# A gated convolution's first pass: the reciprocal moved into VectorE's next step, the normalising to the later half of ScalarE's next step

**Trace summary.** One profiled execution on the slowest core, in us unless ns is written; L12 is line 12 of the kernel. 1 busy time (PEld: TensorE's weight loads), 2 busy tenths in 40 slices (PEclk: granted clock), 3 DMA queues, 4 the chain that ended last, 5 costly groups with the idle time before them and its releaser, 6 DMA issues.

```text
span 3639.1 us, 51905 instructions
## 1 busy us (share of the span) xinstructions
PE 3185.3 (88%) x15076; PEld 2013.9 (55%) x15076; DVE 2998.6 (82%) x2610; ACT 2158.5 (59%) x6413; POOL 1414.0 (39%) x1271
## 2 busy tenths in 40 slices
PE   5688998999999999999998995578888888889988
PEld 4566666666666666666666763334444444444444
DVE  6999898998998998998998994167767777777776
ACT  4677676776776776776676772144454444454443
POOL 2676665766666666675666662000000000000000
PEclk8789999999999999999999997789999999999999
DMA  3266666666667667666666665659998999998998
GB/s 111 101 207 212 183 217 219 182 227 214 186 215 213 184 218 216 188 214 209 184 219 211 185 207 160 171 216 358 366 367 344 356 358 357 365 365 346 354 358 325
DMA packets 234135, 899.31 MB, mean 247 GB/s; under 512 B 80407, under 2 KB 144711, under 8 KB 178375
## 3 DMA queue, kind: packets, MB, share of 16 engines
q1 hardware_dynamic: 233847, 896.16, 71.4%
HBM read 575.64 MB, written 320.43 MB: 246 GB/s over the span
## 4 chain that ended last, share of the span: by engine, by line
POOL 28%; issue 25%; PE 19%; DVE 16%; ACT 8%; DMA 2%; SPq 1%; POOLq 1%; DVEq 0%; ACTq 0%
POOL S L660 10%; PE PS L1230 8%; PE PS L1233 8%; POOL S L673 5%; POOL S L669 5%; DVE S L1073 4%; ACT S L816 4%; ACT S L834 3%; POOL S L666 3%; POOL S L688 2%; DVE S L998 2%; POOL S L683 2%; DVE S L419 2%; DVE S L970 2%; DVE S L423 2%
## 5 line engine op out<-in xcount | busy, mean ns | idle before, releaser
L1122 PE MATMUL PS<-S 120*128 120x392 f32 (+3 forms) x2304 | 787.1, 496 | 86.0 <-DMA S<-p_d 85.4
L834 ACT ACTIVATE S<-PS,S 128x1344 f32<-128x1344 f32 (+1 forms) x384 | 455.2, 1219 | 664.4 <-PE PS L1233 660.8
L1147 PE MATMUL PS<-S 128*128 128x224 f32 x3584 | 753.4, 371 | 42.0 <-issue 24.3
L1230 PE MATMUL PS<-S 112*128 112x448 bf16 (+1 forms) x2688 | 678.2, 361 | 83.1 <-ACT S L834 82.3
L1147 PEld LDWEIGHTS PS<-S 128*128 128x128 f32 x3584 | 710.2, 201 | 63.5 <-issue 37.7
L1073 DVE SCALAR_TENSOR_TENSOR S<-S 128x3136 f32<-128x3136 f32 x128 | 445.7, 3482 | 325.6 <-ACT S L834 325.4
L660 POOL TENSOR_TENSOR S<-S 128x2240 f32<-128x2240 f32 x96 | 475.7, 4956 | 609.2 <-DVE S L967 609.0
L1233 PE MATMUL PS<-S 128*128 128x448 bf16 x2688 | 670.6, 358 | 0.0
L1122 PEld LDWEIGHTS PS<-S 120*128 120x128 f32 x2304 | 460.1, 205 | 328.7 <-issue 320.4
L748 ACT ACTIVATE S<-S 128x56 bf16<-128x56 f32 x2048 | 480.3, 238 | 0.0
L970 DVE TENSOR_REDUCE S<-S 128x28 f32<-128x1568 f32 x256 | 444.1, 1775 | 0.0
(11 more groups left out here) (111 smaller groups left out, 3111.0 us busy)
## 6 DMA issues: line engine op xcount, KB each, us to landing
S<-x SPq DMA_DIRECT2D x256, 1568.0 KB, 9.1
out<-S SPq DMA_DIRECT2D x128, 1568.0 KB, 6.3
S<-p_d SPq DMA_DIRECT2D x768, 122.5 KB
p_d<-S SPq DMA_DIRECT2D x16, 3360.0 KB, 10.6
S<-p_d SPq DMA_DIRECT2D x192, 140.0 KB
z_d<-S SPq DMA_DIRECT2D x128, 196.0 KB, 8.9
S<-z_d SPq DMA_DIRECT2D x16, 1568.0 KB, 11.1
p_d<-S SPq DMA_DIRECT2D x16, 1344.0 KB, 14.1
```

The source lines that it names most:

```text
L834: nc.scalar.activation(AB[:, j % 2, 3 * CH * gr:3 * CH * gr + nb * CH].rearrange("p (n c) -> p n c", c=CH), PS[:, bank:bank + nb, 0:CH], A ...
L1122: last = nc.tensor.matmul(dst, band_[:, tap, :], src, start=(number == 0), stop=(number == TAPS - 1), skip_group_check=True)
L1147: ins = nc.tensor.matmul(PS[:, HSUM, 0:HB], IDN, V[:, i % SLOTS, ch * HB:(ch + 1) * HB], start=(ch == 0), stop=(ch == HW // HB - 1))
L1230: nc.tensor.matmul(dst, GT[0:k, j % 2, s, :], SELR[0:k, j % ROWS, cols], start=(s == 0), stop=False)
```

**Starting point.**

| | before |
|---|---|
| median of 3 runs | 3638.82 us |
| the profiled execution, its own time | 3640.87 us |
| its span in the profile | 3639.1 us |
| mean granted TensorE clock | 0.941 |
| PE busy / share of the span | 3185.3 us / 88% |
| DVE | 2998.6 us / 82% |
| ACT | 2158.5 us / 59% |
| POOL | 1414.0 us / 39% |
| normalising a tile, ACT `L766` | 128 times, mean 2990 ns |
| centred square, ACT `L787` | 128 times, mean 2898 ns |
| running maximum over frames, DVE `L958` | 96 times, mean 3432 ns |

**Reference program.**

```python
def _branch(x5, w, g, b, axis):
    y = jnp.moveaxis(x5, axis, 1)
    p = jnp.stack([y.max(axis=1), y.mean(axis=1)], axis=1)
    z = lax.conv_general_dilated(p, w, (1, 1, 1), [(1, 1)] * 3, ...)
    mu = z.mean(); var = ((z - mu) ** 2).mean()
    z = (z - mu) * lax.rsqrt(var + EPS) * g + b
    return x5 * jnp.moveaxis(jax.nn.sigmoid(z), 1, axis)

def _gn(v, G=32, eps=1e-5):          # group norm, no affine part
    g = v.reshape(B_, G, C_ // G, H_, W_)
    m = jnp.mean(g, axis=(2, 3, 4), keepdims=True)
    s = jnp.var(g, axis=(2, 3, 4), keepdims=True)
    return ((g - m) / jnp.sqrt(s + eps)).reshape(v.shape)

# x5 = _gn(x) as (clip, 8, 256, 56, 56)
x = x + 0.25 * (y1 + y2 + y3 + y4)   # branches over channel, frame, height, width
```

**Change tried.** Two things move in the first pass, and nothing is added or removed. VectorE's reciprocal of tile i stood at the end of VectorE's step i; now it stands in step i+1, behind that step's three two-input operations and ahead of the reductions. ScalarE's step i took tile i-1's `NMR` first, then two rows, then normalised tile i-1; now `NMR` stands behind the tenth row and the normalising behind the twelfth, after the centred square of tile i and ahead of the last four rows, the unit's copies and the root of tile i.

```diff
 # ScalarE, step i
                 prior = lagged(i, 1, first, last)
-                if prior:
-                    j1 = (i - 1) % STEPS
-                    act.wait_ge(rm_up, n)
-                    nc.scalar.activation(NMR[:, j1 % 2:j1 % 2 + 1], RM[:, j1 // T, 0, ...], ACT.Copy,
-                                         scale=RM[:, j1 // T, 2, ...]).then_inc(nmr_up, 1)
                 rows(0, 2)
-                if prior:
-                    v = V[:, j1 % SLOTS, :]
-                    act.wait_ge(nmr_up, n)
-                    nc.scalar.activation(v, v, ACT.Identity, scale=RM[:, j1 // T, 2, ...],
-                                         bias=NMR[:, j1 % 2:j1 % 2 + 1]).then_inc(v_up, 1)
                 for e, q, kind, u in late(b, i):
                     unit(e, q, kind, u)
                 rows(2, 5)
...
                     nc.scalar.activation(JUNK, V[:, slot, :], ACT.Square, bias=RM[:, g0, 0, t0:t0 + 1],
                                          accum_out=SQ[:, par:par + 1]).then_inc(squared, 1)
-                rows(8, AROWS)
+                rows(8, 10)
+                if prior:
+                    j1 = (i - 1) % STEPS
+                    act.wait_ge(rm_up, n)
+                    nc.scalar.activation(NMR[:, j1 % 2:j1 % 2 + 1], RM[:, j1 // T, 0, ...], ACT.Copy,
+                                         scale=RM[:, j1 // T, 2, ...]).then_inc(nmr_up, 1)
+                rows(10, 12)
+                if prior:
+                    v = V[:, j1 % SLOTS, :]
+                    act.wait_ge(nmr_up, n)
+                    nc.scalar.activation(v, v, ACT.Identity, scale=RM[:, j1 // T, 2, ...],
+                                         bias=NMR[:, j1 % 2:j1 % 2 + 1]).then_inc(v_up, 1)
+                rows(12, AROWS)
...
 # VectorE, step i
                     nc.vector.tensor_tensor(HT[:, 0:14 * W], HT[:, 0:14 * W], HT[:, 14 * W:28 * W],
                                             ALU.max).then_inc(h_max, 1)
+                if lagged(i, 1, first, last):
+                    j1 = (i - 1) % STEPS
+                    dve.wait_ge(sigma, n)
+                    nc.vector.reciprocal(RM[:, j1 // T, 2, ...], SG[:, j1 % 2:j1 % 2 + 1]).then_inc(rm_up, 1)
+                if tile_here:
                     for e in range(2):
                         nc.vector.tensor_reduce(half_of(pooled(g, 0, t, 1), e), ...)
...
-                if not last:
-                    g0, t0, p0 = i // T, i % T, i % 2
-                    dve.wait_ge(sigma, n + 1)
-                    nc.vector.reciprocal(RM[:, g0, 2, t0:t0 + 1], SG[:, p0:p0 + 1]).then_inc(rm_up, 1)
```

More of the change, by code:

```diff
@@ L755, in step1 @@
                 prior = lagged(i, 1, first, last)
-                if prior:
-                    j1 = (i - 1) % STEPS
-                    act.wait_ge(rm_up, n)
-                    nc.scalar.activation(NMR[:, j1 % 2:j1 % 2 + 1], RM[:, j1 // T, 0, j1 % T:j1 % T + 1], ACT.Copy,
-                                         scale=RM[:, j1 // T, 2, j1 % T:j1 % T + 1]).then_inc(nmr_up, 1)
-                rows(0, 2)
-                if prior:
-                    v = V[:, j1 % SLOTS, :]
-                    act.wait_ge(nmr_up, n)
-                    nc.scalar.activation(v, v, ACT.Identity, scale=RM[:, j1 // T, 2, j1 % T:j1 % T + 1],
-                                         bias=NMR[:, j1 % 2:j1 % 2 + 1]).then_inc(v_up, 1)
+                rows(0, 2)
                 for e, q, kind, u in late(b, i):
@@ L788, in step1 @@
                                          accum_out=SQ[:, par:par + 1]).then_inc(squared, 1)
-                rows(8, AROWS)
+                rows(8, 10)
+                if prior:
+                    j1 = (i - 1) % STEPS
+                    act.wait_ge(rm_up, n)
+                    nc.scalar.activation(NMR[:, j1 % 2:j1 % 2 + 1], RM[:, j1 // T, 0, j1 % T:j1 % T + 1], ACT.Copy,
+                                         scale=RM[:, j1 // T, 2, j1 % T:j1 % T + 1]).then_inc(nmr_up, 1)
+                rows(10, 12)
+                if prior:
+                    v = V[:, j1 % SLOTS, :]
+                    act.wait_ge(nmr_up, n)
+                    nc.scalar.activation(v, v, ACT.Identity, scale=RM[:, j1 // T, 2, j1 % T:j1 % T + 1],
+                                         bias=NMR[:, j1 % 2:j1 % 2 + 1]).then_inc(v_up, 1)
+                rows(12, AROWS)
                 if tile_here and t2 == T - 1:
@@ L968, in step1 @@
                                             ALU.max).then_inc(h_max, 1)
+                if lagged(i, 1, first, last):
+                    j1 = (i - 1) % STEPS
+                    dve.wait_ge(sigma, n)
+                    nc.vector.reciprocal(RM[:, j1 // T, 2, j1 % T:j1 % T + 1], SG[:, j1 % 2:j1 % 2 + 1]).then_inc(rm_up, 1)
+                if tile_here:
                     for e in range(2):
```

**Forecast.** The prediction took TensorE and VectorE together to bound the first pass; two thirds of TensorE's 52.4 us wait, 35 us in 1500, gave 50 us over the pass, so 3589 us, range 3548 to 3638.

**Effect.** Change in run time: -1.5%.

The changed kernel took 3581.74 us, the median of 4 runs (3571.03 to 3588.66), where the kernel before, run beside it, took 3635.81 us: a ratio of 0.9853, 95% interval 0.9832 to 0.9875, or 54 us less. The profiled execution has a span of 3569.2 us, 70 us under that of before; it is the fastest of the four, and the one profiled before lay above its median, so a part of the 70 us is the spread between runs.

A forecast was written before the change was run, and what follows sets the result against it.

The forecast's parts named there:

- The lockstep: First pass: VectorE's reciprocal waits 93.8 us for the root, ScalarE 181.8 us for the reciprocal, TensorE's mean 52.4 us behind.
- TensorE and VectorE bound the pass together: First pass: both about 93% busy in 1500 us, so at most 7% can return, if both lose their waits.
- The sum: First pass: 35 us gained in 1500, 50 us over about 2150 us; VectorE's waits must shrink by as much.
- The two thirds: First pass: share of TensorE's 52.4 us idle time for its mean taken as gained, 35 us in 1500.
- 4 us of VectorE's wait instead of 10 in a round at the change of clip: Round at 1188.67: VectorE, needing the normalised tile, waits some 4 us instead of 10 for the late root.
- The way to the other side: First pass: late normalise costs VectorE 1 us in half of 128 steps, nothing gained, about 3703 us; slower 0.14.
- the waits for p_d would stay: First pass: the 32.3 us of waits for p_d, in the 1500 us stretch, stay as before.
- the ring: Per first-pass step: root, reciprocal, NMR, normalise, copy, mean, square, variance, next root through three engines; some 15 of 17 us.

**Why the prediction was right, and where its sum was not.**

**The main cause.** The kernel is 54 us faster because VectorE, which sets the pace of most of the first pass, stands still less. Its idle time in a stretch of 1500 us fell from 113.7 to 67.1 us with its work unchanged (2998.6 and 2999.7 us in the whole kernel). For one clip of 16 steps that is 113.7 x 272.5 / 1500 = 20.7 us before and 67.1 x 264.0 / 1500 = 11.8 us after, 8.9 us less, while the clip became 8.5 us shorter. Such a sum holds for any engine whose work stays the same; that VectorE is the one that counts is seen from the steps: nine of 16 are as long as before to within 0.1 us, and VectorE has hardly a gap in them, though waits of TensorE went away there.

What went is the wait at the end of VectorE's step, where the reciprocal waited for ScalarE's root: 93.8 us in 1500 before, none after. About half of it came back, since VectorE now waits 47.5 us for the normalised tile. That is the step of tile 2, at the change of clip, where a store of a unit's result (to z_d) holds ScalarE up in both kernels: 8.6 us of waiting before, 7.5 us after. The time was won in the others: tiles 0 and 8, where VectorE's own work is short (13 us) and ScalarE has a 2.8 us copy more ahead of the root, became 1.9 and 1.7 us shorter, and tile 1, where ScalarE stands behind TensorE and TensorE behind the load of a unit's planes (p_d), 1.8 us. About 2 us of the 8.5 us lie in tiles 13 and 14, where VectorE waited for no root and the trace does not show what it waited for.

**Both moves were needed, and together they give more than the sum of each.** With the reciprocal alone moved the kernel took 0.26% more time, with NMR and the normalise alone moved 0.49% less, with both 1.47% less. With the first alone, ScalarE waits for the later reciprocal at the head of its step, and everything behind it comes late: TensorE's mean waited 83.6 us in 1500 for ScalarE's copy, against 52.4 us before. With the second alone, TensorE is freed from ScalarE (3.5 us), but the root, now behind the normalise, still holds VectorE for 77.4 us. With the normalise moved, the reciprocal's place has a dose: at the end of its step 3618.5 us, 1.8 us into the next 3600.3 us, 6 us into it 3581.7 us, with 92.5, 84.0 and 67.1 us of VectorE's idle time in 1500.

**The lockstep, as the prediction saw it: right in its links.** It said that reciprocal, normalise, copy and mean follow each other through three engines, and that the change takes the first two out of TensorE's way. ScalarE's wait for the reciprocal fell from 181.8 to 12.9 us, TensorE's wait for the copy from 52.4 to 3.9 us. To put the copy alone at the head of ScalarE's step, ahead of the normalise, did not help: the kernel took 0.59% more, since TensorE then waited 62.2 us for the square behind the normalise, and ScalarE 399.7 us at the copy. That speaks for a place of the normalise behind both the copy and the square; no run tried it between them with the reciprocal moved.

**TensorE and VectorE bound the pass together: half wrong.** Both were 93% busy, but in most steps VectorE sets the pace. With NMR and the normalise alone moved, TensorE was freed, ran ahead and stood at the loads of x (44.1 us), and these wait for slots that VectorE, among others, gives back (410.2 us of the DMA queue's waits in 1500, ScalarE 103.6).

**The sum was booked on the wrong engine.** It took two thirds of TensorE's 52.4 us wait as the gain, 50 us over the pass, and came close to the 54 us measured, yet not by that account. Nearly the whole wait went (48.5 us of it), and 32.8 us came back as a new wait of TensorE, for x. About two thirds of the old wait (6.8 of 9.8 us in a clip) fell in VectorE's steps of tiles 3 and 11, which are no shorter after. The two thirds had no row behind them either, so that 50 came close to 54 is in part luck. The term that carries the time is VectorE's idle time, which the prediction only asked to allow the gain: 46.6 us less in 1500.

**4 us of VectorE's wait instead of 10 in a round at the change of clip: the gain there was over-sized.** In that round, read from the timelines of the same clip, VectorE waited 10.00 us before and 6.62 us after. The longest wait of five clips was 9.34, 7.47, 7.33, 10.00 and 8.87 us before (mean 8.6), and 6.64, 9.00, 6.65, 6.62 and 8.99 us after (mean 7.6). What was left out is that a unit's copy on ScalarE waits there for a store to z_d: 7.21 us before, just ahead of the root, and 8.09 us after, at the head of the step. The normalise now has that wait ahead of it, so most of VectorE's wait only changed from one for the root to one for the tile.

**The way to the other side did not come.** VectorE does wait for the late normalise, 47.5 us in 1500, but in 10 waits, about two in a clip around its change, and not in every second step. That the waits for p_d would stay was right: 32.3 and 32.9 us.

**How tight the ring was is settled in part.** One more activation of 1.05 us ahead of the copy cost the kernel before about 12 us and the changed one nothing that can be seen, though it is 134 us of ScalarE's time in each. So the order of before was tight only in a few steps, tiles 0, 4 and 8 above all. Which of the waits around the change of clip (p_d, z_d, the loads of x) sets the rest stays open.

**What to carry to other kernels.**

A mean busy share of 93% on two engines does not say which of them sets the pace: take the length of each step of the loop from the trace, and see which steps are the same whatever is changed and which have slack to give back. Where a small result goes from engine to engine once in each step, look at the whole ring: a late consumer has to be moved together with what feeds it, since either move alone only hands the wait to the next engine. And put the instruction that waits behind work that its engine has to do anyway; here 6 us of such work took away a wait that 1.8 us only cut to less than half. Then look where the wait went: half of it came back one link further on, in the step that a store holds up.

**What the hardware showed.**

**TensorE's clock after a wait.** In the changed kernel the 28 matmuls of a tile's sum took 7.80 us behind a wait of 6.13 us, and 5.46 us in the next step with no wait ahead of them:

```profile
1060.81 7.80 PE L1151 MATMUL PS<-S 128*128 128x224 f32 x28 [6.13 <-DMA S<-x]
...
1081.41 5.46 PE L1151 MATMUL PS<-S 128*128 128x224 f32 x28
```

The granted clock was 0.73 of full speed in 1061 to 1069 us, and 1.00 in 1081.4 to 1087 us. So this wait cost more than its length; in the stretch of 1500 us four more waits of 5.55 to 6.49 us for x are each followed by a sum of 7.14 to 8.28 us. The Trainium skill, TensorE: Matmul & The Clock Gate, Part 1, tells of a gate with two levels, 1.2 and 2.4 GHz, set by how busy the engine has been; this trace agrees as far as it goes: 0.73 is the mean of a stretch that would hold both levels, and 1.00 is the upper one throughout. The changed kernel shows less TensorE work for the same matmuls, 3150.6 against 3185.3 us, at a mean granted clock of 0.948 against 0.941; most of that is in the units' matmuls (758.8 against 787.1 us). This alone does not carry the gain: with the copy first TensorE's busy time was lower than before too (3174.0 us), and the kernel was slower.

**GpSimd behind VectorE's two-input run.** With NMR and the normalise alone moved, one GpSimd operation of 56 elements a partition took 5.99 us, where its mean is 391 ns with the reciprocal alone moved. It began just as VectorE began its two-input operations and ended just behind the last of them (the timelines of GpSimd, then VectorE):

```profile
1005.35 5.99 POOL L683 TENSOR_SCALAR S<-S 128x56 f32<-128x56 f32 x1
...
1005.25 1.77 DVE L956 TENSOR_TENSOR S<-S 128x1568 f32<-128x1568 f32 x1
1006.93 3.42 DVE L960 TENSOR_TENSOR S<-S 128x3136 f32<-128x3136 f32 x1
1010.27 0.97 DVE L969 TENSOR_TENSOR S<-S 128x784 f32<-128x784 f32 x1
```

The Trainium skill, SBUF — State Buffer, Who interferes with whom, says that a VectorE instruction with two SBUF inputs contends with a GpSimd instruction that reads SBUF, and that the port pair they share is an exclusive lock: whichever comes second is blocked, not slowed. The trace agrees, and here GpSimd stood through three such instructions on end. GpSimd's busy time (1414.0 us before, 1465.5 after, 1357.4 with the reciprocal alone moved and 1590.2 with NMR and the normalise alone, for the same 1271 instructions) so seems to tell where VectorE's operations fall, and not only its own work.
